# Attention outputs accumulated in two column halves in some slots, and small group-norm steps moved to GpSimd

## What was changed

In a slot with exactly four tiles, no chunk that needs a bank, and at least four tiles in both neighbouring slots, the pattern becomes `TPTPCUTTV`: U multiplies the first 256 of the 512 query columns of `probs` with the values, and V does the other 256. Every other slot keeps its pattern and multiplies all 512 columns in V. In each group norm the deviation steps, the scale and the shift go from VectorE to GpSimd (a fused square-and-add becomes two instructions there), so a norm has 9 counted steps instead of 8. At the start, GpSimd fills only the first half of the ones in `k_stack` ahead of the first norm, and the second half behind it.

```diff
     PATTERNS = {0: "PCPV", 1: "TPCPV", 2: "TPCTPV", 3: "TPCTPTV", 4: "TPCTTPTV"}
+    HALVES_PATTERN = "TPTPCUTTV"
     CHUNK_PATTERNS = {0: "PPCV", 1: "TPPCV", 2: "TPTPCV", 3: "TPTPTCV", 4: "TPTCTPTV"}
     def beat(self, b):
...
             first, second = kinds[1] == "full", kinds[0] == "full" and kinds[1] == "head"
             own = not first and not second
             pairs = [("pair", 2 * n), ("pair", 2 * n + 1)] if own else []
-            values = []
+            values, ends = [], []
             if first:
-                values.append(("y", self.beats[b - 1][1] // 2))
+                ends.append(("y", self.beats[b - 1][1] // 2))
             elif n > 0:
-                values.append(("values", n - 1))
+                values = [("values", n - 1, 0, 1), ("values", n - 1, 1, 1)]
                 if s == 0:
-                    values.append(("outputs", r - 1))
+                    ends.append(("outputs", r - 1))
             if s == 3 and r % 4 in (3, 0) and r > 0 and not self.follows_full(n - 3):
-                values.append(("back", r - 1))
+                ends.append(("back", r - 1))
             order = []
             chunk = any(c[0] == "chunk" and c[1] not in NO_BANK for c in extra)
-            for step in (self.CHUNK_PATTERNS if chunk else self.PATTERNS)[min(4, len(groups))]:
+            steps = (self.CHUNK_PATTERNS if chunk else self.PATTERNS)[min(4, len(groups))]
+            if len(groups) == 4 and steps == self.PATTERNS[4] and all(
+                    len(self.tiles.get(a, [])) >= 4 for a in (b - 1, b + 1)):
+                steps = self.HALVES_PATTERN
+            for step in steps:
                 if step == "P" and pairs:
                     order.append(pairs.pop(0))
                 elif step == "T" and groups:
                     order += groups.pop(0)
                 elif step == "V":
-                    order += values
+                    order += ([("values", n - 1, 0, 2)] if len(values) == 2 else values) + ends
+                elif step == "U":
+                    order += values[:1]
+                    values = values[1:]
                 elif step == "C":
                     order += extra
             order += sum(groups, [])
             if kinds[3] == "full":
                 m = self.beats[b + 1][1]
-                order += [("scores", m), ("values", n), ("outputs", r), ("scores", m + 1)]
+                order += [("scores", m), ("values", n, 0, 2), ("outputs", r), ("scores", m + 1)]
                 groups = self.tiles_of(b + 1)
                 order += take(len(groups) - 2) + [("back", r)] + take(2)
             return order
...
+                def deviation(layer, i):
+
+                    step0 = GN_STEPS * plan.gn[layer, i]
+                    pool.wait_ge(*taken("gn1", layer, i))
+                    nc.gpsimd.tensor_tensor(dev[:, :], mv[:, 0, 0:1], gmean[:, :], ALU.subtract
+                                            ).then_inc(gn_step, 1)
+                    pool.wait_ge(gn_step, step0 + 4)
+                    nc.gpsimd.tensor_tensor(dev[:, :], dev[:, :], dev[:, :], ALU.mult).then_inc(gn_step, 1)
+                    pool.wait_ge(gn_step, step0 + 5)
+                    nc.gpsimd.tensor_tensor(var_in[:, :], dev[:, :], mv[:, 0, 1:2], ALU.add).then_inc(gn_step, 1)
+
+                def scale_and_shift(layer, i):
+
+                    step0 = GN_STEPS * plan.gn[layer, i]
+                    pool.wait_ge(rstd_ready, plan.roots[layer, i] + 1)
+                    if plan.gn[layer, i] > 0:
+                        pool.wait_ge(h_ready, plan.gn[layer, i])
+                    nc.gpsimd.tensor_tensor(gscale[:, :], rstd[:, 0:1], vec_of(layer, 0), ALU.mult
+                                            ).then_inc(gn_step, 1)
+                    pool.wait_ge(gn_step, step0 + 7)
+                    nc.gpsimd.tensor_tensor(gshift[:, 0:1], gmean[:, :], gscale[:, :], ALU.mult
+                                            ).then_inc(gn_step, 1)
+                    pool.wait_ge(gn_step, step0 + 8)
+                    nc.gpsimd.tensor_tensor(gshift[:, 1:2], vec_of(layer, 1), gshift[:, 0:1], ALU.subtract
+                                            ).then_inc(gn_step, 1)
+
...
-                for half in range(2):
+                def fill(half, stack, value, ready):
-                    nc.gpsimd.memset(k_stack[first:first + ROWS // 2, :].bitcast(F32), 1.0).then_inc(ones_ready, 1)
-                    pool.wait_ge(ones_ready, half + 1)
+                    nc.gpsimd.memset(stack[first:first + ROWS // 2, :].bitcast(F32), value).then_inc(ready, 1)
+
+                fill(0, k_stack, 1.0, ones_ready)
+                pool.wait_ge(ones_ready, 1)
...
                     else:
                         pe.wait_ge(f_y, before[1] + 1)
 
-                def values(u):
+                def values(u, start, count):
+
                     r, key = u // KT, u % KT
                     first, a, i = heads_of(r)
+                    columns = slice(HALF // 2 * start, HALF // 2 * (start + count))
                     pe.wait_ge(exp_done, 2 * (u + 1))
-                    if key == 0:
+                    if key == 0 and start == 0:
                         before = plan.outs_before["values", r]
                         if r == 0:
                             pe.wait_ge(products_kept, 2)
                         wait_for_outs(before)
                     for n in range(GROUP):
                         at = (HD + 1) * (2 * first + n)
-                        last = nc.tensor.matmul(outs[2 * HD * n:2 * HD * (n + 1), :],
+                        last = nc.tensor.matmul(outs[2 * HD * n:2 * HD * (n + 1), columns],
                                                 v_heads[:, i, key, at:at + 2 * HD],
-                                                probs[:, plan.prob[u], n, :],
-                                                start=key == 0, stop=key == KT - 1)
-                    last.then_inc(pv_done, 1)
+                                                probs[:, plan.prob[u], n, columns],
+                                                start=key == 0 and start == 0,
+                                                stop=key == KT - 1 and start + count == 2)
+                    if start + count == 2:
+                        last.then_inc(pv_done, 1)
 
                 def full_scores(n):
                     k, layer, i = full_stage(n)
...
                     elif kind == "gn1":
                         dve.wait_ge(bank_full, plan.use[item] + 1)
                         nc.vector.tensor_copy(gmean[:, :], bank_of(item)[:, 0:1]).then_inc(taken_by["dve"], 1)
-                        dve.wait_ge(*taken(name, layer, i))
-                        nc.vector.tensor_tensor(dev[:, :], mv[:, 0, 0:1], gmean[:, :], ALU.subtract
-                                                ).then_inc(gn_step, 1)
-                        dve.wait_ge(gn_step, step0 + 4)
-                        nc.vector.scalar_tensor_tensor(var_in[:, :], dev[:, :], dev[:, :], mv[:, 0, 1:2],
-                                                       ALU.mult, ALU.add).then_inc(gn_step, 1)
                     elif kind == "gn2":
                         dve.wait_ge(bank_full, plan.use[item] + 1)
                         nc.vector.tensor_scalar(var_eps[:, 0:1], bank_of(item)[:, 0:1], GN_EPS, None, ALU.add
                                                 ).then_inc(taken_by["dve"], 1)
-                    elif kind == "apply":
-                        dve.wait_ge(rstd_ready, plan.roots[layer, i] + 1)
-                        if plan.gn[layer, i] > 0:
-                            dve.wait_ge(h_ready, plan.gn[layer, i])
-                        nc.vector.tensor_tensor(gscale[:, :], rstd[:, 0:1], vec_of(layer, 0), ALU.mult
-                                                ).then_inc(gn_step, 1)
-                        dve.wait_ge(gn_step, step0 + 6)
-                        nc.vector.tensor_tensor(gshift[:, 0:1], gmean[:, :], gscale[:, :], ALU.mult
-                                                ).then_inc(gn_step, 1)
-                        dve.wait_ge(gn_step, step0 + 7)
-                        nc.vector.tensor_tensor(gshift[:, 1:2], vec_of(layer, 1), gshift[:, 0:1], ALU.subtract
-                                                ).then_inc(gn_step, 1)
```

More of the change, by code:

```diff
@@ L49 @@
 AX_X = mybir.AxisListType.X
-GN_STEPS, LN_STEPS = 8, 8
+GN_STEPS, LN_STEPS = 9, 8
 NO_BANK = ("stats", "apply", "lnstats0", "lnstats1", "lnapply0", "lnapply1")
@@ L385, in count @@
         self.gn, self.ln, self.roots, self.tile_nth = {}, {}, {}, {}
+        self.norms_before = {}
         self.pairs_before, pairs_held = {}, {}
@@ L419, in count @@
                 self.ln[item[2:]] = len(self.ln)
+                self.norms_before[item[2:]] = len(self.gn)
             if kind == "chunk" and item[1] in ("gn2", "lnstats1"):
@@ L449, in count @@
         for item in self.order:
-            if item[0] == "values" and item[1] % KT == 0:
```

(21 more changed lines are left out.)

## What the kernel has to compute

```python
def block0(x):                       # block 1 is the same with its own norm (32 groups), biases, and xn + h
    xn = group_norm(x, scale, bias)  # 16 groups, over (pixels, channels of the group)
    q, k, v = split(xn @ w_qkv)      # 8 heads, 16 channels each, 1024 tokens
    o = softmax(q @ k.T / 4) @ v
    return o @ w_out + b_out + x
def block2(x):                       # layer norm over channels; block 3: group norm, 32 groups
    hn = layer_norm(x) * g + b
    q, k, v = hn @ Wq + bq, hn @ Wk + bk, hn @ Wv + bv     # one head of 128 channels
    return x + softmax(q @ k.T / sqrt(128)) @ v @ Wp + bp
```

## Baseline

| | |
|---|---|
| median of three runs | 2384.53 us (2384.07 to 2387.73) |
| profiled execution | 2385.74 us, span 2383.7 us |
| PE busy | 2232.8 us, 94% |
| DVE busy | 1784.8 us, 75% |
| ACT busy | 1473.9 us, 62% |
| POOL busy | 124.8 us, 5% |
| chain that ended last | PE 68%, DVE 22%, ACT 6% |
| L1012 part_max, DVE | x2048, 1290.1 us busy, 287.8 idle before |
| L1263 values, PE | x4096, 551.8 us busy |

### One profiled run, no edit

The page is one execution under the profiler, slowest core; times in us unless marked ns, Lnnn a source line. Parts: engine busy times, 40 slices in busy tenths (PEclk is TensorE's granted clock), DMA queues, the critical chain, the costliest instruction groups (busy, mean ns, idle before and its releaser), DMA issues.

```text
span 2383.7 us, 34395 instructions
## 1 busy us (share of the span) xinstructions
PE 2232.8 (94%) x13298; PEld 1160.7 (49%) x13298; DVE 1784.8 (75%) x3349; ACT 1473.9 (62%) x1722; POOL 124.8 (5%) x119
## 2 busy tenths in 40 slices
PE   5999899999999999999999999999999999999999
PEld 3333333333633367333663337633375334744888
DVE  5898798889688876788768876788867886773443
ACT  1566566667467754677447774477745876467555
POOL 3000000000000000000000000000000000000000
PEclk7899999999999999999999999999999999999999
DMA  5403041221131203021130301304022021000000
GB/s 148 107 2 100 26 99 63 55 81 28 57 60 40 69 27 85 15 80 29 41 85 2 105 3 42 84 2 107 1 70 47 2 80 29 5 6 1 5 5 19
DMA packets 55218, 113.78 MB, mean 48 GB/s; under 512 B 6288, under 2 KB 9104, under 8 KB 54928
## 3 DMA queue, kind: packets, MB, share of 16 engines
q1 hardware_dynamic: 55056, 111.58, 17.7%
HBM read 55.98 MB, written 54.53 MB: 46 GB/s over the span
## 4 chain that ended last, share of the span: by engine, by line
PE 68%; DVE 22%; ACT 6%; issue 4%; POOL 1%; SPq 0%; DMA 0%; ACTq 0%; DVEq 0%; POOLq 0%
PE outs L1263 15%; PE work L1211 15%; DVE part_max L1012 15%; PE outs L1301 9%; PE pairs L1279 8%; PE pairs L1137 5%; PE pairs L1239 5%; ACT probs L888 4%; PE work L1188 3%; PE work L1182 2%; PE pairs L1188 2%; DVE o_turn L1024 1%; DVE stats L935 1%; PE pairs L1182 1%; DVE neg_max L1044 1%
## 5 line engine op out<-in xcount | busy, mean ns | idle before, releaser
L1012 DVE TENSOR_REDUCE part_max<-work 128x1 f32<-128x512 f32 x2048 | 1290.1, 680 | 287.8 <-PE work L1211 285.1
L888 ACT ACTIVATE probs<-pairs 128x1024 f32<-128x1024 f32 x1024 | 1006.2, 1022 | 409.3 <-PE pairs L1239 396.9
L1211 PE MATMUL work<-k_stack,q_stack 62*128 62x512 f32 x2048 | 784.9, 464 | 54.5 <-DVE part_max L1012 38.8
L1211 PEld LDWEIGHTS work<-k_stack,q_stack 62*128 62x128 f32 x2048 | 327.2, 187 | 658.1 <-DVE part_max L1012 464.0
L1239 PE MATMUL pairs<-q_stack,k_stack 64*128 64x512 f32 x2048 | 583.4, 438 | 14.5 <-ACT probs L888 12.8
L1263 PE MATMUL outs<-probs,v_heads 128*32 128x512 f32 x4096 | 551.8, 611 | 0.1
L895 ACT ACTIVATE probs<-pairs,neg_max 128x1024 f32<-128x1024 f32 x128 | 142.7, 1115 | 288.6 <-DVE neg_max L1044 288.6
L1239 PEld LDWEIGHTS pairs<-q_stack,k_stack 64*128 64x128 f32 x2048 | 265.7, 186 | 77.9 <-ACT probs L888 58.4
L1301 PE MATMUL outs<-v_full,probs 128*128 128x128 f32 x2048 | 252.8, 276 | 7.5 <-issue 7.5
L1301 PEld LDWEIGHTS outs<-v_full,probs 128*128 128x128 f32 x2048 | 246.5, 191 | 25.5 <-issue 17.0
L1044 DVE TENSOR_REDUCE neg_max<-pairs 128x1 f32<-128x1024 f32 x128 | 156.5, 1222 | 131.1 <-PE pairs L1279 130.8
(11 more groups left out here) (113 smaller groups left out, 1019.5 us busy)
## 6 DMA issues: line engine op xcount, KB each, us to landing
k_scratch<-parts SPq DMA_DIRECT2D x96, 256.0 KB
q_scratch<-parts SPq DMA_DIRECT2D x96, 256.0 KB
k_stack<-k_scratch SPq DMA_DIRECT2D x64, 384.0 KB, 9.8
q_stack<-q_scratch SPq DMA_DIRECT2D x64, 384.0 KB, 10.9
q_stack<-shift_parts SPq DMA_DIRECT2D x256, 4.0 KB
tmp<-x SPq DMA_DIRECT2D x7, 512.0 KB, 3.7
out<-y SPq DMA_DIRECT2D x14, 256.0 KB, 2.0
w<-weights SPq DMA_DIRECT2D x1, 1152.0 KB, 7.3
```

Source lines behind the costliest of these rows:

```text
L888: nc.scalar.activation(probs[:, plan.prob[u], 2 * n:2 * n + 2, :], pairs[:, plan.half["pair", t], :, :], ACT.Exp, scale=HEAD_SCALE).then_i ...
L1012: nc.vector.tensor_reduce(part_max[:, r % 2, column:column + 1], bank_of(("tile", r, n)), AX_X, ALU.max, negate=True).then_inc(tile_max, 1)
L1211: nc.tensor.matmul(bank_of(("tile", r, n)), qs[rows, i, a, heads, P * t:P * (t + 1)], ks[rows, i, keys, heads, :], start=True, stop=True). ...
```

## On the chip

The kernel needs nearly the same time, 0.26% less.

The kernel after took 2380.0 us (median of 20 runs, 2376.49 to 2383.49) against 2385.89 us for the kernel before, run beside it (median of 20). The ratio is 0.9974 with a 95% interval of 0.9968 to 0.998. By the medians that is 5.9 us faster, where 14.5 us had been forecast. The profiled execution took 2381.49 us, with a span of 2379.7 us against 2383.7 us.

The account below looks back on a forecast made before the run. The prediction took TensorE and VectorE as both nearly full in calm slots before 600 us, with VectorE's 2.48 us as the slot's floor. 2384.5 - 10 (cut) - 5 (norms) = about 2370 us, range 2356 to 2385 us.

Parts of the forecast that it names:

- 0.12 us net in each of some 80 slots, 10 us: Calm four-tile slots before 600 us: cutting the values evens tile arrival and shortens VectorE's 0.22 us wait; 10 us gained.
- The price of the cut: In each cut slot, both halves pay their own staggered start over four column groups: 0.05 to 0.15 us lost.
- Pairing the last two tiles: In cut slots, the last two tiles stand adjacent on opposite array halves and overlap; no separate size given.
- The norms: 5 us: 24 group norms: five small instructions leave VectorE, 21 us in all; 5 us counted, as VectorE nears its limit in ten.
- The tail: Two norms at the end, with both means in one beat: longer GpSimd steps lose a microsecond or so.
- Nothing net at the start: At the start, the first inverse root skips waiting for the second memset; the slower GpSimd chain takes that back.
- The rival: Doubled matmuls cost net 0.1 us in 80 slots, GpSimd chains cancel the norms' gain: 2392 us; slower by over 0.2%: 0.08.

## Afterwards

### Why the forecast had the direction right and the size wrong

**The outcome.** The change gained 5.9 us (0.26%), where 14.5 us had been forecast. The larger part seems to come from the norms: the small norm steps on GpSimd with the later memset, alone, made the kernel 0.21% faster (ratio 0.9979, interval 0.997 to 0.9988: 5.0 us), and the cut values alone 0.07% (ratio 0.9993, interval 0.9984 to 1.0002: 1.7 us). The two intervals overlap a little, so the order of the two is likely, not certain. The forecast had 5 us for the norms and 10 us for the cut. The main cause of the shortfall is the cut: it brought 1.7 us in place of 10.

**The step that failed: 0.12 us net in each of some 80 slots, 10 us.** The count was right (78), and so was the mechanism in a calm slot (one with no norm, projection or output chunk in it or beside it): VectorE's wait of 0.22 us vanished and the slot went from 2.70 to 2.51 us. Even the 0.12 us held in a whole round of calm slots: with the cut alone, eight of them took 21.55 us for 22.54, 0.12 us a slot. (The slot at the round's end, where VectorE also transposes the outputs in 0.70 us and takes a reciprocal in 0.25 us, had no gap to close and grew by 0.11 us.) Two things were missed.

- *The slots near other work had nothing to give by themselves.* With the cut alone, VectorE took up its tiles 6.4 us earlier over the stretch with the cut slots (worked out from the traces, undisturbed slots only), 0.08 us a cut slot. Two kernels show where this comes from. With only the 33 slots cut that have a chunk in or beside them, the tiles moved by 0.0 us and the time not at all (ratio 1.0004, 0.9995 to 1.0013). With only the 45 others cut, they moved by 4.7 us, and the ratio was 0.9986 (0.9977 to 0.9995), within the intervals as good as all 78. The remaining 1.7 us came only with both kinds cut.
- *The granted clock was lower.* The forecast had no term for it. With all 78 slots cut and nothing else changed, the mean granted clock was 0.9776 (+- 0.0005), against 0.9804 (+- 0.0002) before. At 1.35 us per 0.001 (the slope over 138 runs, within kernels; 0.95 in this kernel) that is 3.7 us (2.6 us). 6.4 - 3.7 = 2.7 us, near the 1.7 us measured and inside its interval. With only the 45 calm slots cut the clock was 0.9793 (+- 0.0006). At the lower level, 1.2 GHz, one values product took 1.93 us in place of 1.07. That the clock is lower is measured over many runs; what it costs rests on a slope, and what in the new plan lowers it is open.

So of the 10 us, about 3.6 us were missing because the gain of a calm slot was taken for all 78, and 2.6 to 3.7 us more went with the lower clock.

**The price of the cut: 0.05 to 0.15 us a slot.** The size was right for TensorE: apart, each half took 0.57 us to the start of the next product, 1.14 us for both, against 1.00 us for the whole product, 0.14 us more. It didn't lengthen a calm slot, as VectorE set the slot's length. With both halves back to back in the old place, 16 instructions of 256 columns took 1.07 us like 8 of 512, the slots kept their length, and the kernel's ratio was 1.0007 (0.9998 to 1.0016).

**Pairing the last two tiles.** It was named as a second source of gain. The new order with the values uncut left the slot at 2.70 us and the time at 0.9997 of before (0.9987 to 1.0006): the order alone brings nothing that can be seen.

**The norms: 5 us.** The size was met; where the reasoning placed it, nothing was gained, so the match is partly luck. It placed the gain where VectorE is near its limit, in some ten of the norms. Between 111 and 570 us, where five of the 24 norms stand and VectorE is fullest, the norms alone moved VectorE's tiles by -0.5 us, which is none within the accuracy of the method, and its waits for tiles grew from 41.9 to 47.8 us: the freed time became idle. What can be located is about 1.4 us in undisturbed slots after 600 us, where the forecast had TensorE as the limit, and 1.3 us by the granted clock (0.9814 for 0.9804, by the same slope). The rest of the 5 us, some 2 to 3 us, is not located. The tail did lose a little, as the forecast said: from the last exponential of the head stages to the end, the lead of this kernel fell from 3.4 to 2.8 us. Nothing net at the start held as well: VectorE's first tile started at 44.38 us, and at 44.34 us before.

**The rival.** It had the kernel slower, at 2392 us, by dearer matmuls and longer GpSimd chains. The dearer matmuls were there (0.14 us a slot), but in calm slots hidden behind VectorE. A small step takes 190 ns on GpSimd for 159 ns on VectorE; TensorE's waits for the deviation grew from 3.1 us to 4.6 us over the whole run, too little to turn the result.

### What to carry to other kernels

Closing a gap of the limiting engine gains only in the slots that have the gap. Follow the same engine through a whole round, with its transposes and the slots around other work, before you multiply by the number of slots. To compare two such traces, line up the same instruction on the limiting engine, tile by tile; another engine that merely runs ahead shows gains and losses that cancel. And where TensorE's clock drops to its lower level near waits, compare the granted clock of many runs of each kernel, as a single trace shows only one draw of it. Here a lower mean clock went with the loss of about half of what the slots had gained; no run here shows what lowered it.

### What was not expected of the hardware

- A values product on four column groups takes the same time whole or cut when the halves follow each other: 1.07 us for 8 instructions of 512 columns and for 16 of 256. With other products between them the halves cost TensorE 1.14 us in place of 1.00 us.
- The mean granted clock differs between plans that do nearly the same work: 0.9804 +- 0.0002 before, 0.9776 +- 0.0005 with 78 values products cut in the new order, 0.9796 +- 0.0003 with the same 78 cut in the old order.
- The executions of one kernel spread over some 8 us (2381.45 to 2389.9 us for the kernel before, 33 runs), and much of that spread goes with the granted clock: the correlation of time and clock over those runs is -0.80.
